# Batch weights of the second layer summed by VectorE inside the first layer's routed tiles; dense spans, first entry and bank waits rearranged

## The chip, the cores and the metric

The kernel runs on one core of a Trainium2 chip. The metric is the device time in microseconds (us) of one launch. The core has five engines that each run their own instruction stream and meet only through semaphores: TensorE (PE, with its weight loads PEld), VectorE (DVE), ScalarE (ACT), GpSimd (POOL) and SyncE (SP), which here issues nearly all transfers. All data is 32-bit float.

## The reference

Eight batches of 256 tokens with 256 channels pass two layers. Cut to what matters:

```python
# layer 0
h = x @ (W_base + 2 * sum_e cond[b,e] * Bs[e] @ As[e]).T + b_base      # one matrix for each batch b
xn = layernorm(h) * ln_g + ln_b
abel = gelu(xn @ aw1 + ab1) @ aw2 + ab2                                # dense, hidden width 1024
moe = sum over the 2 best of 6 experts of gate * (gelu(xn @ ew1 + eb1) @ ew2 + eb2)
nonabel = moe @ expm(g0) @ expm(g1) @ expm(g2) @ expm(g3)              # four 256x256 exponentials
gate = sigmoid([abel, nonabel] @ gc_w + gc_b)
x = x + h + abel * (1 - gate) + nonabel * gate
# layer 1
w_bot[b] = sum_g cond[b,g] * weight[g] * mask                          # one 256x256 matrix for each batch
c = x @ w_bot[b].T + bias
routed = sum over the 2 best of 14 experts of gate * silu(rmsnorm(c) * rw @ W1) @ W2
shared = sum over 2 experts that all rows pass                         # dense
x = x + routed + shared
```

The matrices `w_bot[b]` (eight sums of eight masked 256x256 matrices) depend on the inputs alone, so they can be made at any time before layer 1 begins.

## The kernel before, in words

Tokens are cut into 16 tiles of 128 rows (`NT`). Each engine's stream is written out by hand as a list of functions, in the same order of stages; there is no planner. `unrolled` writes the steps of a stage one by one; `pipeline` writes the first and last steps one by one and puts the others into a loop of two steps. In a step, tile `k - lag` is handled by each part of the work at its own lag, so several tiles are in flight. The order of an engine's work is the order of the code, and an instruction that waits holds everything behind it on its engine.

The stages, with the names that the text below uses:

1. **Layer 0's entry** (`prepare`, `layer0_weights`, `entry(0)`): eight batch matrices (`lora_product` on TensorE, `add_base` on VectorE), then one tile a step: row product (line 1516), a row addition with a running sum (line 1027), the negative mean (1029), a pass (x - mean) * ln_g (1030), the squares on ScalarE (781), variance and power on GpSimd, a last pass (989) and the transposes. Between them stand the squares of the four generators (`product`, line 1644, from step 6 on every other step) and eight dense chunks (`dense_chunk`, line 1612, at the steps of `CHUNK_STEP`) of the first block of 512 rows. `keep_awake` is a product of zeros.
2. **Routing**: VectorE ranks the experts; GpSimd scatters each row to its two places in a queue in HBM (line 704).
3. **Dense block 1 and the exponentials** on TensorE; VectorE forms the polynomials. Then two pair products (the rotation is their product).
4. **Layer 0's routed tiles** (`routed(0)`): 37 tiles of 128 queue rows. SP loads a queue tile, TensorE transposes it, multiplies it with the expert's first weights (the hidden product, line 1743) and, a step later, with the second ones (the answer, line 1758). VectorE copies the expert's first weights (1304), adds the hidden bias (1320) and the answer's bias (1331), each behind a read of the expert table into a register; ScalarE applies GELU; SP stores the answer. From step 2 to 5 SP also loads the weights and the mask of `w_bot` (lines 572, 573), and GpSimd multiplies them (716).
5. **Batch weights** (`masked_weights`): TensorE makes the rotation product and eight products with a 128x128 matrix `kron` that holds cond times an identity (line 1698); VectorE copies them out of PSUM, SP stores them to HBM (line 601) and loads them back as `w_bot`. Layer 1's first units are loaded behind the stores.
6. **Dense blocks 2 and 3** of layer 0 (lines 1791 and 1804, hidden products and outputs), while GpSimd gathers the answers (729).
7. **Layer 1's entry**, a dense block started in it, dense block 1, routed tiles (39, each shared by two experts), dense blocks 2 and 3, and the final sums: VectorE adds the gathered answers to all tiles and then the dense outputs of the last four. TensorE's outputs alternate between two banks of PSUM, so the third output of a block waits for VectorE's addition of the first.

The slots `units[:, 0:16]` (8 KB a partition each) hold generators, batch matrices and expert weights in turn; `ring` holds the rows of the entry, then `low_all`, then the copied first weights, then the dense hidden columns.

## Time and profile before

| | |
|---|---|
| time, median of 3 runs | 673.93 us (673.78 to 676.1) |
| profiled execution | 677.51 us, of which the span is 675.7 |
| TensorE busy | 647.5 us (96%), weight loads 504.3 (75%) |
| VectorE, ScalarE, GpSimd busy | 330.7 (49%), 253.1 (37%), 183.0 us (27%) |
| moved by DMA | 91.61 MB, 136 GB/s over the span |
| granted TensorE clock, mean | 0.990 of 2.4 GHz |

The span runs from the first instruction to the last. A busy share is an average over stages; what a stage waits for is read from the timeline of the engine that is nearly always busy, here TensorE, where a hole is shown as the idle time ahead of a piece of work with its releaser.

### The profile page before, as it was taken

The numbers are of one execution on the slowest core, as the hardware profiler recorded it, in microseconds if no ns is written. First come the engines' busy times: TensorE is split into PE (matmuls) and PEld (weight loads), VectorE is DVE, ScalarE is ACT, GpSimd is POOL, SyncE is SP. The second block draws the span as 40 slices with busy tenths as digits, with TensorE's granted clock in tenths as the row PEclk, the third lists the DMA queues.
The fourth block names the chain that finished last, engine by engine and source line by source line (L and its number), as shares of the span: only waits on it lengthen the run. The fifth ranks groups of instructions, "written<-read, shape, count | busy, mean of one in ns | idle before, by whom it ended". The sixth has DMA issues, their size and how long they took to land.

```text
span 675.7 us, 16959 instructions
## 1 busy us (share of the span) xinstructions
PE 647.5 (96%) x5671; PEld 504.3 (75%) x5672; DVE 330.7 (49%) x884; ACT 253.1 (37%) x507; POOL 183.0 (27%) x239
## 2 busy tenths in 40 slices
PE   7799999989999999999989999988999999999998
PEld 5575768778999999847578857477887788785756
DVE  5655795847444544334377756013444444341063
ACT  1355422122222222121316652214767766773120
POOL 2533387306000000077303324760000000002770
PEclk9999999999999999999999999997999999999999
DMA  8996533554222222178941042722222222212361
GB/s 321 390 395 194 174 108 119 178 210 134 70 70 69 70 70 76 42 202 300 396 180 43 2 188 80 263 99 58 66 70 62 62 66 75 68 47 64 101 189 52
DMA packets 57938, 91.61 MB, mean 136 GB/s; under 512 B 9520, under 2 KB 49072, under 8 KB 54576
## 3 DMA queue, kind: packets, MB, share of 16 engines
q1 hardware_dynamic: 51760, 74.39, 32.3%
q0 software_dynamic: 6144, 16.79, 7.8%
q8 instruction: 19, 0.31, 0.2%
q14 instruction: 15, 0.12, 0.1%
HBM read 58.65 MB, written 32.51 MB: 135 GB/s over the span
## 4 chain that ended last, share of the span: by engine, by line
PE 75%; POOL 9%; issue 4%; DMA 4%; DVE 4%; SPq 3%; ACT 0%; POOLq 0%; DVEq 0%; ACTq 0%
PE ps L1743 21%; PE ps L1761 10%; PE ps L1758 10%; PE ps L1804 7%; PE ps L1791 6%; PE ps L1448 6%; POOL queue L704 5%; PE ps L1644 4%; PE ps L1516 3%; POOL units L729 2%; PE ps L1612 2%; POOL z_all L729 2%; PE ps L1627 2%; PE ps L1551 2%; DMA units<-in_units 2%
## 5 line engine op out<-in xcount | busy, mean ns | idle before, releaser
L1743 PEld LDWEIGHTS ps<-z_all,ring 128*64 128x64 f32 (+1 forms) x3088 | 152.0, 151 | 10.4 <-issue 4.5
L1743 PE MATMUL ps<-z_all,ring 128*64 128x64 f32 (+1 forms) x3088 | 154.9, 236 | 2.3 <-DVE ring L1304 1.5
L729 POOL DMA_INDIRECT z_all<-answer,pos_i x32 | 31.0, 969 | 292.9 <-DMA answer<-z_all 283.7
L1791 PE MATMUL ps<-znt,units 128*128 (+1 forms) x192 | 83.7, 594 | 2.2 <-DVE units L1285 1.0
L1804 PE MATMUL ps<-units,ring 128*128 128x256 f32 x384 | 84.1, 379 | 0.1
L704 POOL DMA_INDIRECT queue<-z_all,pos_i x64 | 69.1, 1079 | 53.6 <-DVE units L1140 19.0
L1804 PEld LDWEIGHTS ps<-units,ring 128*128 128x128 f32 x384 | 72.9, 190 | 12.9 <-issue 2.9
L1761 PE MATMUL ps<-units,z_all 128*64 x312 | 73.8, 380 | 0.0
L1791 PEld LDWEIGHTS ps<-znt,units 128*128 128x128 f32 x192 | 36.2, 190 | 47.1 <-issue 46.0
L1758 PE MATMUL ps<-units,z_all 128*128 x296 | 70.3, 381 | 0.9 <-issue 0.9
L881 ACT ACTIVATE z_all<-z_all 128x512 f32<-128x512 f32 x37 | 23.3, 629 | 107.4 <-DVE z_all L1320 107.4
L1758 PEld LDWEIGHTS ps<-units,z_all 128*128 128x128 f32 x296 | 53.3, 190 | 7.4 <-issue 1.7
L1763 PE MATMUL ps<-z_all 128*64 128x256 f32 x236 | 57.4, 380 | 0.0
L873 ACT ACTIVATE ring<-units,col 128x512 f32 x78 | 51.9, 716 | 14.0 <-PE ps L1804 14.0
L1448 PE MATMUL ps<-con,z_all 128*128 128x128 f32 x248 | 45.7, 284 | 7.6 <-DMA z_all<-queue 5.6
L1761 PEld LDWEIGHTS ps<-units,z_all 128*64 128x64 f32 x312 | 39.7, 137 | 17.3 <-issue 0.4
L1333 DVE COPY z_all<-ps 128x256 f32<-128x256 f32 x39 | 16.6, 425 | 68.8 <-PE ps L1763 68.8
L1448 PEld LDWEIGHTS ps<-con,z_all 128*128 128x128 f32 x248 | 29.9, 143 | 24.8 <-issue 16.0
L1311 DVE TENSOR_SCALAR ring<-units,col 128x512 f32 x78 | 34.4, 483 | 19.5 <-issue 19.5
L886 ACT ACTIVATE z_all<-ps 128x512 f32<-128x512 f32 x39 | 23.3, 598 | 50.8 <-PE ps L1743 50.8
L1304 DVE COPY ring<-units 128x1024 f32 x37 | 31.3, 849 | 19.3 <-issue 19.2
L1353 DVE TENSOR_TENSOR res<-ps,res 128x256 f32<-128x256 f32 x16 | 6.7, 424 | 64.6 <-PE ps L1804 59.8
(191 smaller groups left out, 898.6 us busy)
## 6 DMA issues: line engine op xcount, KB each, us to landing
units<-in_units SPq DMA_DIRECT2D x24, 1024.0 KB, 10.2
z_all<-queue SPq DMA_DIRECT2D x76, 128.0 KB, 2.0
answer<-z_all SPq DMA_DIRECT2D x76, 128.0 KB, 1.7
queue<-units SPq DMA_DIRECT2D x1, 4992.0 KB, 16.6
queue<-ring SPq DMA_DIRECT2D x1, 4736.0 KB, 31.7
units<-in_x_cols SPq DMA_DIRECT2D x4, 512.0 KB, 9.2
res<-in_x_rows SPq DMA_DIRECT2D x4, 512.0 KB, 10.9
units<-in_w1c SPq DMA_DIRECT2D x4, 512.0 KB, 5.4
```

The source lines that it names most:

```text
L704: nc.gpsimd.indirect_dma_start(queue[l], bass.IndirectOffsetOnAxis(pos_i[:, k, t:t + 1].bitcast(U32), 0), z_all[:, t, :], None).then_inc(y ...
L729: nc.gpsimd.indirect_dma_start(to, None, answer[l], bass.IndirectOffsetOnAxis(pos_i[:, k, t:t + 1].bitcast(U32), 0)).then_inc(y.gather[t / ...
L873: i = nc.scalar.activation(q_w1[:, s, 1, k * HID:(k + 1) * HID], flat[:, bass.ds(at + k * HID, HID)], ACT.Copy, scale=rms_flat[:, bass.ds( ...
L1304: V.tensor_copy(q_w1[:, s, 0, :], flat[:, bass.ds(at, W2_AT)]).then_inc(y.w1, 1)
L1311: i = V.tensor_scalar(q_w1[:, s, 0, k * HID:(k + 1) * HID], flat[:, bass.ds(at + k * HID, HID)], rms_flat[:, bass.ds(at // (UNIT // KC) + ...
L1448: return nc.tensor.transpose(to, block, ident)
L1743: i = mm(ps[2 + s][to, c * P + a * SEG[l]:c * P + (a + 1) * SEG[l]], q_w1[:, s, a, at:at + SEG[l]], q_col[:, s, k, of], start=(k == 0), st ...
L1758: i = mm(ps[6 + s][:, 0:D], q_hidc[:, s, c, :], flat[:, bass.ds(at + W2_AT + c * D, D)], start=(c == 0), stop=(c == HC - 1))
L1761: mm(ps[6 + s][0:HALF, 0:D], q_hidc[:, s, c, 0:HALF], flat[:, bass.ds(w2_at + c * D, D)], start=(c == 0), stop=(c == HC - 1))
L1763: i = mm(ps[6 + s][HALF:P, 0:D], q_hidc[:, s, c, HALF:P], second_w2(s, c), start=(c == 0), stop=(c == HC - 1))
L1791: m = mm(ps[2 + c % 4][:, :], units[:, u, at:at + P], znt[:, k, bass.ds(i * BLK, BLK)], start=(k == 0), stop=(k == KC - 1))
L1804: m = mm(ps[6 + j % 2][:, 0:D], hid_col[:, c, j * P:(j + 1) * P], units[:, u, at:at + D], start=(c == 0), stop=(c == 2 * HC - 1))
```

## The change

Batch weights. `kron`, its eight products, their copies, the stores to HBM and the loads back are gone. SP loads the mask into two rows' place (16 loads, after the last normalised tile) and the weights (16 loads of 16 partitions, in step 1 of the routed tiles) so that a partition holds one input channel. GpSimd multiplies them in two pieces of 128x2048. The eight conds are spread over all partitions by one small product with ones. In steps 4 to 35 of layer 0's routed tiles VectorE adds two pieces of 128x512 a step into `w_bot`, which now has slots 4 and 5; VectorE's stream of that stage is written out in full instead of as a loop. The pair products move into step 1 and the rotation product into step 3 of the routed tiles.

Spans. Layer 1's dense work is cut into spans of 4, 4, 1, 3 and 4 tiles; the first three stand ahead of the routed tiles, where two blocks of 4 stood.

Layer 0's entry. Six warm-up products for four; the rows are loaded in two parts and the dense units ahead of the later inputs; the batch matrices use three banks, one matrix a step; the squares stand at steps 4, 6, 8, 10; two products of zeros go; VectorE's row addition stands first in the step and ScalarE makes the mean; the wait for the small constants moves to the first transposes.

Bank waits. The waits for all outputs or answers at the end of a stage are replaced by waits ahead of the first use of the banks.

```diff
-WARM_UP = 4
-DENSE_BEFORE = (2, 2)
+WARM_UP = 6
+DENSE_BEFORE = 2
+
+
+SPANS = ((0, 4), (4, 4), (8, 1), (9, 3), (12, 4))
+SPANS_BEFORE = 3
+TILES_BEFORE = sum(n for _, n in SPANS[:SPANS_BEFORE])
...
-        ROW_STEPS = (3, 1)
+        ROW_STEPS = (2, 1)
...
-        CHUNK_STEP = (7, 9, 11, 13, 15, 16, 17, 18)
-        WEFF_BANK = (3, 4, 5, 7)
+        CHUNK_STEP = (7, 9, 11, 12, 13, 15, 17, 18)
+        SQUARE_STEP = (4, 6, 8, 10)
+        WEFF_BANK = (3, 4, 7)
+        FIRST_ROWS = 3 * D
...
-            sp.dma_start(row[:, :], rows).then_inc(s_rows, 16)
+            sp.dma_start(row[:, 0:FIRST_ROWS], rows[:, 0:FIRST_ROWS]).then_inc(s_rows, 16)
...
+            for s in range(2):
+                sp.dma_start(units[:, 8 + s, :], units0[s]).then_inc(s_dense0, 16)
+            sp.dma_start(row[:, FIRST_ROWS:], rows[:, FIRST_ROWS:]).then_inc(s_more_rows, 16)
...
+            sp.wait_ge(L[0].norm, NT)
+            for tb in range(TBLOCKS):
+                k, at = divmod(tb * LANES, P)
+                sp.dma_start(masks[k][at:at + LANES, :], mask1c[0:LANES, tb * D:(tb + 1) * D]).then_inc(s_wc, 16)
...
+            def load_weights():
+
+                sp.wait_ge(s_prod, 3 * GENS)
+                sp.wait_ge(s_poly, POLY_CUBE)
+                by_lane = w1c.rearrange("(g l) (tb o) -> l tb g o", l=LANES, o=D)
+                for tb in range(TBLOCKS):
+                    k, at = divmod(tb * LANES, P)
+                    sp.dma_start(wfull[at:at + LANES, k, :, :], by_lane[:, tb, :, :]).then_inc(s_wc, 16)
...
+                    if l == 0 and st.i is None and st.k == 1:
+                        load_weights()
...
-            tb = WCHUNK // D
-            for q in range(NWCHUNK):
-                sp.wait_ge(s_wev, 2 * q + 2)
-                for b in range(B):
-                    sp.dma_start(
-                        wbot_dram[b].rearrange("(tb tl) o -> tl tb o", tl=LANES)[:, q * tb:(q + 1) * tb, :],
-                        mch[q][b * LANES:(b + 1) * LANES, :].rearrange("p (tb o) -> p tb o", tb=tb)
-                    ).then_inc(s_wst, 16)
-
...
-            sp.wait_ge(s_wst, 16 * B * NWCHUNK)
+            sp.wait_ge(s_wacc, B * B)
...
+                nc.gpsimd.tensor_tensor(shares[:, :, :], crep[:, :].unsqueeze(2).broadcast_to([P, B, B]),
+                                        ident[:, 0:P:LANES].unsqueeze(1).broadcast_to([P, B, B]), ALU.mult).then_inc(s_shares, 1)
+                pool.wait_ge(s_wc, 32 * TBLOCKS)
+                for k in range(KC):
+                    nc.gpsimd.tensor_tensor(wfull[:, k, :, :], wfull[:, k, :, :],
+                                            masks[k].unsqueeze(1).broadcast_to([P, B, D]), ALU.mult).then_inc(s_wmul, 1)
...
+                        if l == 0:
+                            nc.scalar.activation(neg_mean[:, s:s + 1], row_sum[:, s:s + 1], ACT.Copy, scale=-1.0 / D).then_inc(y.mean, 1)
+                            act.wait_ge(y.mean, t + 1)
...
+                    if l == 0 and st.has(0):
+                        s, t = st.slot(0), st.tile(0)
+                        stat.start(t)
+                        dve.wait_ge(y.cond_mm, t + 1)
+                        after(dve, y.sq, st, 0, 2)
+                        after(dve, s_res, st, 0, 2)
+                        stat.did(V.scalar_tensor_tensor(c_row[:, s, :], ps[t % 3][:, 0:D], 1.0, r("b_base"),
+                                                         ALU.mult, ALU.add, accum_out=row_sum[:, s:s + 1]))
...
+            def masked_weights(n):
+
+                first, g = n // B * 2, n % B
+                if n == 0:
+                    dve.wait_ge(s_rp, 3)
+                    dve.wait_ge(s_share, 1)
+                    dve.wait_ge(s_wmul, KC)
+                for a in range(2):
+                    b = first + a
+                    to, of, by = wbot[:, b, :, :], wfull[:, :, g, :], share[:, b * B + g:b * B + g + 1]
+                    if g == 0:
+                        V.tensor_scalar(to, of, by, None, ALU.mult).then_inc(s_wacc, 1)
+                    else:
+                        dve.wait_ge(s_wacc, 2 * (n - 1) + a + 1)
+                        V.scalar_tensor_tensor(to, of, by, to, ALU.mult, ALU.add).then_inc(s_wacc, 1)
 
             def routed(l):
...
+                    if l == 0 and st.i is None and st.k == W1_LAG:
+                        for j in range(2):
+                            dve.wait_ge(s_rp, j + 1)
+                            V.tensor_copy(PU_[:, j, :, :].rearrange("p k c -> p (k c)"), ps[6 + j][:, :]).then_inc(s_rc, 1)
+                        dve.wait_ge(s_sharemm, 1)
+                        V.tensor_copy(share[:, :], ps[4][:, 0:B * B]).then_inc(s_share, 1)
+                    if l == 0 and st.k == WACC_FIRST:
+                        rotation()
...
+                    if l == 0 and 0 <= st.k - WACC_FIRST < B * B // 2:
+                        masked_weights(st.k - WACC_FIRST)
+
+                if l == 0:
+                    unrolled(PAIRS[0], STORE_LAG, step)
+                else:
+                    pipeline(dve, PAIRS[l], STORE_LAG, step)
...
+            for t in range(TILES_BEFORE):
+                add_dense(t)
             routed(1)
-            for i in range(DENSE_BEFORE[1], NBLK - 1):
...
+                    if g == LATER[1]:
+                        pe.wait_ge(L[0].doc, 1 + GROUP * DENSE_BEFORE)
...
+            def rotation_pairs(turns):
 
                 pe.wait_ge(s_sqtc, GENS * turns + 2)
                 product(ps[6], A_[:, 1], AT_[:, 0]).then_inc(s_rp, 1)
                 pe.wait_ge(s_sqtc, GENS * turns + GENS)
                 product(ps[7], AT_[:, 2], A_[:, 3]).then_inc(s_rp, 1)
-
-            def masked_weights():
-                pe.wait_ge(s_kron, 1)
...
-            def masked_weights():
-                pe.wait_ge(s_kron, 1)
-                pe.wait_ge(L[0].oc, PAIRS[0])
-                product(ps[7], PU_[:, 0], PU_[:, 1]).then_inc(s_rp, 1)
-                for q in range(NWCHUNK):
-                    pe.wait_ge(s_wmul, q + 1)
-                    for a in range(2):
-                        if q == NWCHUNK - 1 and a == 1:
-                            pe.wait_ge(s_rc, 3)
-                        mm(ps[2 * q + a][:, :], kron, wch[q][:, a * 512:(a + 1) * 512], start=True, stop=True
-                           ).then_inc(s_wmm, 1)
-                pe.wait_ge(s_wev, 2 * NWCHUNK)
-
...
+                    if l == 0 and st.i is None and st.k == OUT_LAG:
+                        product(ps[5], PU_[:, 0], PU_[:, 1]).then_inc(s_rp, 1)
...
-                pe.wait_ge(y.oc, PAIRS[l])
...
+                    if after_routed:
+                        pe.wait_ge(y.oc, PAIRS[0])
...
-                pe.wait_ge(y.doc, 1 + 4 * (blocks[-1] + 1))
+            def span(index):
+
+                y = L[1]
+                first, n = SPANS[index]
+                for c in range(2 * HC):
+                    if c >= 4:
+                        pe.wait_ge(y.da, 2 * HC * index + c - 3)
+                    for k in range(KC):
+                        at = k * HID + (c % HC) * P
+                        m = mm(ps[2 + c % 4][:, 0:n * P], units[:, DENSE_SLOT[1] + c // HC, at:at + P],
+                               znt[:, k, first * P:(first + n) * P], start=(k == 0), stop=(k == KC - 1))
+                    m.then_inc(y.dh, 1)
+                if index >= SPANS_BEFORE:
+                    pe.wait_ge(y.oc, PAIRS[1])
+                for j in range(n):
+
+                    pe.wait_ge(y.doc, first + j)
+                    for c in range(2 * HC):
+                        if j == 0:
+                            pe.wait_ge(y.da, 2 * HC * index + c + 1)
+                        at = W2_AT + (c % HC) * D
+                        m = mm(ps[6 + (first + j) % 2][:, 0:D], hid_col[:, c, j * P:(j + 1) * P],
+                               units[:, DENSE_SLOT[1] + c // HC, at:at + D], start=(c == 0), stop=(c == 2 * HC - 1))
+                    m.then_inc(y.do, 1)
 
             layer0_weights()
```

VectorE's order inside a layer 0 routed tile. Before, the part from the weight copy (`ring<-units`) over the hidden bias (`eb_col`) to the answer's bias:

```order
L1304 COPY ring<-units 128x1024
L1317 TENSOR_LOAD table
L1317 ISA x2
L1320 ISA
L1320 TENSOR_TENSOR z_all<-ps,eb_col 128x512
L1326 TENSOR_LOAD table
L1326 ISA x2
L1331 ISA
L1331 TENSOR_TENSOR z_all<-ps,z_all 128x256
```

And the same part of VectorE's stream now (`units<-units,top` is `w_bot` with one cond of one batch):

```order
L1329 COPY ring<-units 128x1024
L1350 TENSOR_LOAD table
L1350 ISA x2
L1353 ISA
L1353 TENSOR_TENSOR z_all<-ps,eb_col 128x512
L1359 TENSOR_LOAD table
L1359 ISA x2
L1364 ISA
L1364 TENSOR_TENSOR z_all<-ps,z_all 128x256
L1310 SCALAR_TENSOR_TENSOR units<-units,top 128x512 x2
```

Two operations are added at the end of a tile's part; the next tile's weight copy stands behind them.

TensorE's order at the end of layer 0's routed tiles, where the last answer product (`units,z_all`) is followed by the rotation, kron and dense hidden products (`znt`), before:

```order
L1758 MATMUL ps<-units,z_all 128x256
L1644 MATMUL ps<-units 128x256 x4
L1698 MATMUL ps<-units 128x512 x8
L1811 UNCONDITIONAL_BRANCH
L1811 ISA
L1791 MATMUL ps<-znt,units 128x512
```

and now:

```order
L1789 MATMUL ps<-units,z_all 128x256
L1840 UNCONDITIONAL_BRANCH
L1840 ISA
L1819 MATMUL ps<-znt,units 128x512
L1819 ISA
L1819 MATMUL ps<-znt,units 128x512 x7
```

The dense hidden products follow the last answer directly; the kron products are nowhere else, and the rotation product stands behind the first answer.

TensorE's order ahead of layer 1's routed tiles, from the outputs of dense block 0 over a dense block (`znt,units`, then `units,ring`) to the transposes of queue tiles and the first hidden product (64x64), before:

```order
L1597 MATMUL ps<-units 128x256 x32
L1791 MATMUL ps<-znt,units 128x512 x16
L1804 MATMUL ps<-units,ring 128x256 x32
L1448 MATMUL ps<-con,z_all 128x128 x6
L1743 MATMUL ps<-z_all,ring 64x64 x32
```

and now:

```order
L1631 MATMUL ps<-units 128x256 x32
L1852 MATMUL ps<-znt,units 128x512 x16
L1864 MATMUL ps<-units,ring 128x256 x32
L1852 MATMUL ps<-znt,units 128x128 x16
L1864 MATMUL ps<-units,ring 128x256 x8
L1481 MATMUL ps<-con,z_all 128x128 x6
L1770 MATMUL ps<-z_all,ring 64x64 x32
```

One tile's 16 hidden products and 8 output products stand between the block and the transposes.

## Rows read from the trace of the kernel before

**Rows 1.** TensorE's timeline, entry: start, duration, work, [idle ahead <- releaser], us.
```profile
10.01 1.13 PE L1516 MATMUL ps<-units 128*128 128x256 f32 x4 [2.31 <-DMA col<-in_cols]
...
31.23 2.77 PE L1612 MATMUL ps<-znt,units 128*128 128x512 f32 x4 [2.28 <-DMA units<-in_units]
...
64.95 7.17 PE L1627 MATMUL ps<-units 128*128 128x256 f32 x32 [0.34 <-DVE small_i L1191]
```

**Rows 2.** Chain that ended last, entry: start and duration in us, what.
```profile
38.04 0.87 PE ps L1516 x4
38.91 1.72 PE ps L1612 x4
```

**Rows 3.** Table by stretch: length, busy PE, PEld, DVE, ACT, POOL, granted clock.
```profile
31.00:36.00 5.00, 4.76 (x12) 2.86 (x13) 0.18 (x1) 0.37 (x1) 0.90 (x2) 0.66 1.02 426
...
460.20:467.00 6.80, 6.80 (x135) 6.63 (x136) 1.54 (x4) 3.03 (x5) 0.00 (x0) 0.59 0.09 22
```

**Rows 4.** VectorE's timeline, entry.
```profile
18.18 1.28 DVE L957 TENSOR_TENSOR units<-ps,units 128x512 f32<-128x512 f32 x2
...
20.47 0.42 DVE L1027 SCALAR_TENSOR_TENSOR ring<-ps,row 128x256 f32<-128x256 f32 x1 [0.21 <-DVE z_all L989]
...
21.13 0.48 DVE L1030 SCALAR_TENSOR_TENSOR ring<-ring,neg_mean,row 128x256 f32<-128x256 f32 x1
```

**Rows 5.** Chain that ended last, layer 0's routed tiles.
```profile
137.42 3.59 PE ps L1644 x16
...
150.09 1.78 PE ps L1743 x16
...
174.24 1.78 PE ps L1743 x16
...
263.80 1.78 PE ps L1743 x16
```

**Rows 6.** VectorE's timeline, routed tiles, while GpSimd masks.
```profile
163.57 2.87 DVE L1304 COPY ring<-units 128x1024 f32 x1 [0.60 <-issue]
166.36 0.68 DVE L1320 TENSOR_TENSOR z_all<-ps,eb_col 128x512 f32<-128x512 f32 x1
...
167.29 1.91 DVE L1304 COPY ring<-units 128x1024 f32 x1
```

**Rows 7.** VectorE's groups by form, 60 to 300 us: count, busy us, mean ns.
```profile
L1216 DVE SCALAR_TENSOR_TENSOR units<-units 128x512 f32<-128x512 f32 x24 | 14.8, 681 | 0.0
```

**Rows 8.** SP's queue, timeline: start and duration of the issues.
```profile
130.21 11.36 SPq L584 DMA_DIRECT2D z_all<-queue  x3
...
289.07 15.52 SPq L601 DMA_DIRECT2D wbot<-units  x32
```

**Rows 9.** The page's transfers: count, size of each, median us to landing.
```profile
z_all<-queue SPq DMA_DIRECT2D x76, 128.0 KB, 2.0
...
wbot<-units SPq DMA_DIRECT2D x32, 64.0 KB, 2.9
```

**Rows 10.** GpSimd's timeline, routed tiles.
```profile
158.46 10.19 POOL L716 TENSOR_TENSOR units<-units 128x1024 f32<-128x1024 f32 x4 [16.26 <-DMA units<-in_mask1c]
```

**Rows 11.** TensorE's timeline, end of layer 0's routed tiles.
```profile
280.13 3.79 PE L1758 MATMUL ps<-units,z_all 128*128 x16
...
294.44 13.99 PE L1791 MATMUL ps<-znt,units 128*128 x32 [0.98 <-DVE units L1285]
```

**Rows 12.** TensorE's timeline, start of layer 1's routed tiles.
```profile
456.75 1.13 PE L1448 MATMUL ps<-con,z_all 128*128 128x128 f32 x4 [3.59 <-DMA z_all<-queue]
459.60 0.69 PE L1448 MATMUL ps<-con,z_all 128*128 128x128 f32 x2 [1.72 <-DMA z_all<-queue]
460.22 6.46 PE L1743 MATMUL ps<-z_all,ring 128*64 128x64 f32 x128
```

**Rows 13.** VectorE's timeline, the tail.
```profile
661.69 0.48 DVE L1411 SCALAR_TENSOR_TENSOR res<-z_all,gate_w,res 128x256 f32<-128x256 f32 x1 [5.12 <-DMA units<-answer,pos_i]
...
665.36 0.93 DVE L1353 TENSOR_TENSOR res<-ps,res 128x256 f32<-128x256 f32 x2
```

241 lines of the change are left out of this document (108 added, 133 removed).

## The prediction

> **What bounds the kernel now.** I read the page's busy line first (in the table above), then TensorE's timeline for its holes, then who fills them. TensorE is busy 96% of the span; the 28 idle us and a few slow stretches are all that waiting can cost, the rest is its own work. The holes lie in four places. (1) Layer 0's entry, up to 64.95: 2.31 us for the small constants and 2.28 us for the dense weights [rows 1]. After the second the granted clock is 0.66, a mixture of the 1.2 and 2.4 GHz levels [rows 3], and a dense chunk takes 2.77 us instead of 1.72 [rows 1, 2]. (2) The start of layer 0's routed tiles. (3) Their end, 283.92 to 294.44: the rotation product, the batch-weight products and two waits [rows 11]. (4) Ahead of layer 1's routed tiles, 453.2 to 460.2, where the queue rows land late [rows 12]. The tail is not TensorE's: VectorE waits until 661.69 for gathered answers, and its last additions follow at 665.36 [rows 13]. The profiled execution took 677.51 us (span 675.7 and 1.8 around it), 3.6 us above the median of the runs, 673.93. I sum against it and take the sum off the median.
>
> **Term 1, end of layer 0's routed tiles: 10.5 us gone.** The last answer products end at 280.13 + 3.79 = 283.92, the dense block starts at 294.44 [rows 11]. The eight products with the kron matrix leave TensorE, the rotation product moves into the tiles (it is in term 3), and the wait for the last copied answers now stands ahead of the dense outputs, half a block later, where it is long over. Nothing is late in its place: the dense hidden products need only transposed rows and units loaded long before. The 32 stores of the batch weights and their reloads go too [rows 9]. Range 9.8 (if a copy of about 0.7 us stays ahead) to 10.5.
>
> **Term 2, the sums on VectorE: hidden.** Each of 32 steps gets two operations of 128x512, SBUF to SBUF; the nearest row is 0.681 us [rows 7]. A tile has 3.73 us, (263.80 - 174.24) / 24 [rows 5]. VectorE now spends on it a weight copy of 0.69 us (undisturbed, in the timeline), a bias addition of 0.68 and an answer addition of about 0.42; with 1.36 that is 3.15. The reads of the expert table that stand ahead of each cost nothing while VectorE is behind: after the copy that ends near 166.4, bias, answer and the next copy all start by 167.29, without a hole [rows 6]. Behind the two sums are queued the next weight copy, which TensorE needs more than a tile later, and the next bias addition, about 0.5 us late against a slack of one answer and one hidden product, 3.5 us. I take 0; if the reads were not hidden this is the slow rival below.
>
> **Term 3, the start of the routed tiles: 1 us gained, between 3 gained and 8 lost (17 at the very worst).** Before, the pair products start at 137.42, tile 2's hidden product at 150.09 and tile 8's at 174.24, 1.76 us more than six tiles of 3.73 [rows 5]: SP loads weights and masks between queue tiles, and GpSimd's masking, 10.19 us [rows 10], holds VectorE's copies (2.87 us instead of 0.69 [rows 6]). After, the pairs stand behind two transposes, so the first hidden product starts near 141.3. But SP issues 16 loads of 128 KB behind queue tile 1, from about 131 [rows 8], and queue tile 2 stands behind them. If T is when these have landed, TensorE transposes tile 2 at T at the earliest, then does a hidden product, an answer and the rotation product, and reaches tile 2's hidden product at T + 5.8. Against 150.09 + 1.76 the difference is T - 146.1. SP issues one in 15.52 / 32 = 0.49 us [rows 8], so T is 141 at best; then GpSimd's two pieces of 5.1 us catch a copy, and the difference is 0. (The gain of 3 is T = 143.) The nearest transfers over 16 partitions are the stores of 64 KB, 32 issued in 15.5 us and landing after 2.9 [rows 8, 9]: at least 135 GB/s, so 2 MB in 15.5 us and T = 149. A queue tile of 128 KB lands in 2.0 us [rows 9]; 16 of these one after the other would make T = 163. I take 145, between the issue's pace and the stores', the nearest row. The sums' own wait for the masks (T + 10.2) falls at the end of VectorE's fifth step, where TensorE has work until about T + 13.
> The Trainium skill, "SBUF — State Buffer", "Door 1: The DMA port swizzle", says that a transfer over partitions 0 to 15 reaches 4 of 16 ports, 104 GB/s measured, and its section on issuing two DMAs that transfers over different partitions serialise. By it T would be an estimated 153 and this term 7 lost. The stores above moved faster than that, which speaks against full serialising, though they read SBUF where these write it.
>
> **Term 4, layer 0's entry: 5.5 us, between 3 and 8.** Shorter first rows, a wait for the constants moved from the first product to the first transpose, and dense weights ahead of later inputs: by the sizes of the loads 7.4 MB instead of 9.9 MB precede the end of the second dense unit, whose landing at 31.2 [rows 1] moves to about 24. The first dense chunk then waits for the steps, not the load. A VectorE step is the row addition 0.42 and its accumulator 0.08, two passes over the row of 0.48 each, one base addition 0.64 [rows 4] and gaps, 2.3 us; TensorE's is two products of 0.87 [rows 2] and transposes, 1.95, plus 1.8 (half of 3.59, [rows 5]) where a square falls. From a first row addition near 10 that puts the first chunk at 28.3, not 31.23, at full clock. From there TensorE has 29.2 us of work (8 chunks of 1.72, 8 row products of 0.87, 2 squares, transposes, logits) and perhaps 2 us of waits near steps 14 to 17, where the square's norms stand ahead of a tile's last pass and no chunk covers them: end 59.5 instead of 64.95. The mean on ScalarE costs some 0.3 us in place of 0.15, but lies beside VectorE's pass over an earlier tile. Two more warm-up products cost up to 1.1 us, which is inside. Ceiling: the two holes, the slow clock (31.23 to 36.1 holds 2.9 us of work, 2 us), two dropped products and waits for rows, about 8.
> Another 0.5 us: the first transposes of the exponentials no longer wait for the dense outputs (bounds 0 and 0.5).
>
> **Term 5, the dense spans: 3.8 us lost, between 0.4 and 6.6.** One tile (3.5 us hidden, 3.5 us out) now fills the hole from 453.2. But rows that were transposed at 456.75 wait until 460.2, and queue tile 2 is loaded only behind tile 0's transposes: 2.6 us, as in the rows [rows 12]. The hidden product starts near 463.3 instead of 460.22. What comes back is clock: now the first two take 6.46 us [rows 12] at a granted 0.59 [rows 3]; at 2.4 GHz they take 3.7. End 467.0 to 469.7 against 466.68; I take 1.5 lost. The 7 us taken off the end are not got back, since the last two outputs wait for VectorE's addition at 665.36, behind the gathers [rows 13], which start with the last routed answer as before. TensorE then stands idle for nearly 8 us and may run its last two outputs partly at 1.2 GHz: 2 us lost after 31.23, 2.7 after 460; I take 2.3.
>
> **Sum.** -10.5 + 0 - 1 - 5.5 - 0.5 + 3.8 = -13.7: 663.8 for the profiled execution, 660.2 for the median.
>
> **Rivals.**
> The 16 loads move one after the other, each for some 1.5 us, half way between 0.97 (128 KB at the stores' rate) and 2.0 (a queue tile by itself): T near 154, 9 us worse than taken, 669. For it: loads and queue tiles share SP's queue. Against: the stores' rate. The skill's rule above leads the same way.
> The entry keeps its pace, because the step chain through ScalarE and GpSimd, not the loads, sets it: 5 us worse, 665. For: VectorE's steps of over 2 us. Against: 4.6 us of waiting for loads.
> Slower than before: VectorE sets the routed pace. Place: the 32 steps with sums. If the table reads and their gaps of some 0.4 us each are not hidden, a step is 3.15 + 1.25 = 4.4 us, and 32 x 0.7 = 21 us are added: 682. It decides the sign from 4.16 us a step (13.7 / 32 above 3.73). For: such gaps stand in the steady state of the timeline. Against: the backlog rows, where they vanish [rows 6].
> The change does less than it says, if the sums outlast the routed tiles or hold layer 1's weight loads: the 10.5 us shrink to between 0 and 2, 669 to 671.
>
> **How the numbers follow.** Forecast 0.60; serialised loads 0.12; entry's pace 0.12; VectorE's pace 0.09; less than it says 0.07. The likeliest gives 660.2, with its own range from 652 (the favourable bounds) to 669. The range to hold 8 in 10 is 651.5 to 672, which takes in the second, the third and the last. About 0.5% (3.4 us) is what a measurement tells from no change. Faster by more than that (under 670.6): the forecast, the next two, part of the last, 0.81. Within: 0.10. Slower: 0.09.
>
> **What would show it.** No kron products and no hole ahead of layer 0's dense block; the routed pace at 3.73 with VectorE's sums after each answer; tile 2's transposes waiting for a queue load near 145; the first dense chunk near 28 at a granted clock of 1.0; a hole of 2 to 3 us ahead of layer 1's first hidden product and one of some 8 us ahead of the last two outputs. A pace over 3.8, or TensorE waiting for VectorE's bias in each tile, would make the prediction wrong; so would a tail that ends before the gathers let it.

## The result, and the profile after

The changed kernel takes 672.79 us (median of 20 runs, 669.65 to 675.42); the kernel before took 675.54 us beside it (20 runs, 673.71 to 678.22). The ratio is 0.9957, 95% interval 0.9945 to 0.997: faster by 0.43%, or 2.75 us, where 13.7 us had been forecast. The time lies 0.8 us above the range that was given, 651.5 to 672. Profile against profile the span fell by 5.0 us, from 675.7 to 670.7. Those 5.0 us can be followed stage by stage; what lies between 5.0 and 2.75 is taken up behind the experiments.

The page's busy lines of the changed kernel (busy us, share of the span, instructions):

```profile
span 670.7 us, 16875 instructions
PE 641.8 (96%) x5689; PEld 508.1 (76%) x5690; DVE 353.7 (53%) x925; ACT 258.6 (39%) x531; POOL 176.5 (26%) x237
```

TensorE is busy 5.7 us less (647.5 before), VectorE 23 us more. TensorE's idle is about as large as before (28.9 us for 28.2): it has moved. TensorE's timeline shows where. First the entry (start us, us, engine, line, operation, count, idle ahead in brackets), to be held against [rows 1]:

```profile
28.55 1.88 PE L1646 MATMUL ps<-znt,units 128*128 128x512 f32 x4
...
60.61 3.72 PE L1661 MATMUL ps<-units 128*128 128x256 f32 x16 [0.34 <-DVE small_i L1210]
```

The first dense chunk starts without a wait and at full clock, 1.88 us in place of 2.77; the entry ends 4.34 us earlier (the second row is cut off where the view ends; its start is what counts). Next the start and the end of layer 0's routed tiles, against [rows 5] and [rows 11]; L1481 are transposes of queue tiles, L1770 hidden products, L1789 answers, L1678 the pair and rotation products:

```profile
134.65 0.44 PE L1481 MATMUL ps<-con,z_all 128*128 128x128 f32 x2 [0.32 <-DMA z_all<-queue]
134.93 3.62 PE L1678 MATMUL ps<-units 128*128 128x256 f32 x16
138.38 0.33 PE L1727 MATMUL ps<-top,con 128*128 128x64 f32 x2
138.55 2.00 PE L1770 MATMUL ps<-z_all,ring 128*128 128x128 f32 x16
145.61 0.69 PE L1481 MATMUL ps<-con,z_all 128*128 128x128 f32 x2 [5.06 <-DMA z_all<-queue]
146.10 3.62 PE L1770 MATMUL ps<-z_all,ring 128*128 128x128 f32 x16
149.51 0.63 PE L1481 MATMUL ps<-con,z_all 128*128 128x128 f32 x2
149.94 2.29 PE L1789 MATMUL ps<-units,z_all 128*128 x8
152.07 1.89 PE L1678 MATMUL ps<-units 128*128 128x256 f32 x8
153.79 1.95 PE L1770 MATMUL ps<-z_all,ring 128*128 128x128 f32 x16
...
282.64 3.79 PE L1789 MATMUL ps<-units,z_all 128*128 x16
286.27 13.90 PE L1819 MATMUL ps<-znt,units 128*128 x32
```

Two things are to be seen. At the end of the stage the 10.5 us of [rows 11] are gone: the dense block follows the last answer directly. At its start TensorE stands 5.06 us for queue tile 2, and then works slowly: the hidden product of 146.10 takes 3.62 us, that of 153.79 takes 1.95. The stretch of the weight loads, the idle and the time behind it, each with its length, the busy time of PE, PEld, DVE, ACT and POOL, the granted clock, the busy share of the DMA engines (it adds up the times of packets, so it can pass 1) and GB/s:

```profile
134.00:141.00 7.00, 6.24 (x38) 5.40 (x38) 2.99 (x6) 0.74 (x2) 0.00 (x0) 1.00 1.15 168
...
140.50:145.60 5.10, 0.05 (x1) 0.00 (x0) 1.39 (x2) 0.63 (x1) 0.27 (x1) 0.83 0.77 130
145.60:152.00 6.40, 6.39 (x28) 6.10 (x29) 0.69 (x1) 1.26 (x3) 6.40 (x2) 0.60 0.06 20
```

SP's own rows name what queue tile 2 (the first of the last row's three) stands behind, the 16 loads of the batch weights:

```profile
126.82 8.46 SPq L587 DMA_DIRECT2D units<-in_w1c  x16
135.33 11.34 SPq L598 DMA_DIRECT2D z_all<-queue  x3
```

What moved in the meantime is shown by the rate of all transfers, in 40 slices of 0.8 us from 118 us on:

```profile
GB/s 0 123 102 430 430 225 0 0 0 0 113 133 420 379 369 370 166 163 160 161 161 159 163 165 165 168 178 175 175 179 184 173 99 24 6 0 59 105 0 0
```

From 126.0 to 130.8 us 1.43 MB move, mostly at 369 to 420 GB/s. Ahead of the weight loads on SP's queue stand the second expert unit (1.05 MB, issued at 125.4) and queue tiles 0 and 1 (0.26 MB), and these fill most of it. From 130.8 to 143.6 the rate is 159 to 184 GB/s: 2.16 MB in 12.8 us, about the 2.1 MB of the weight loads. So the loads, though issued from 126.82 on, moved almost wholly from 130.8 on.

From tile 2 on the pace of the tiles is 3.73 us, and VectorE's rows of one tile show the two sums (L1310) between an answer's addition and the next copies, with 0.78 us to spare:

```profile
203.03 0.42 DVE L1364 TENSOR_TENSOR z_all<-ps,z_all 128x256 f32<-128x256 f32 x1 [0.78 <-PE ps L1789]
203.37 1.41 DVE L1310 SCALAR_TENSOR_TENSOR units<-units,top 128x512 f32<-128x512 f32 x2
204.69 0.69 DVE L1329 COPY ring<-units 128x1024 f32 x1
205.30 0.68 DVE L1353 TENSOR_TENSOR z_all<-ps,eb_col 128x512 f32<-128x512 f32 x1
```

Layer 1's routed tiles begin behind the brought-forward tile (128x128 chunks and its outputs), against [rows 12]; and the last outputs, which [rows 13] bounded from VectorE's side:

```profile
445.57 3.73 PE L1852 MATMUL ps<-znt,units 128*128 128x128 f32 x32
449.14 3.62 PE L1864 MATMUL ps<-units,ring 128*128 128x256 f32 x16
452.60 0.60 PE L1481 MATMUL ps<-con,z_all 128*128 128x128 f32 x4
455.03 0.44 PE L1481 MATMUL ps<-con,z_all 128*128 128x128 f32 x2 [1.83 <-DMA z_all<-queue]
455.40 4.21 PE L1770 MATMUL ps<-z_all,ring 128*64 128x64 f32 x128
...
643.96 7.07 PE L1864 MATMUL ps<-units,ring 128*128 128x256 f32 x32
659.07 8.97 PE L1864 MATMUL ps<-units,ring 128*128 128x256 f32 x32 [8.04 <-DVE res L1391]
```

The hole of [rows 12] is filled and the first two hidden products are faster (4.21 us for 6.46), but a new hole of 8.04 us stands in the tail, and the outputs behind it take 8.97 us where those ahead of it take 7.07.

### The profile page after: what moved, and what is told of

It reads as the page before. It is cut to its first block and busy times, and to the rows that moved or that the text cites. A ratio compares the mean times of both kernels' runs of the same rounds, so it can differ in the third digit from the quotient of the medians.

```text
span 670.7 us, 16875 instructions
## 1 busy us (share of the span) xinstructions
PE 641.8 (96%) x5689; PEld 508.1 (76%) x5690; DVE 353.7 (53%) x925; ACT 258.6 (39%) x531; POOL 176.5 (26%) x237
## 5 line engine op out<-in xcount | busy, mean ns | idle before, releaser
L1770 PEld LDWEIGHTS ps<-z_all,ring 128*64 128x64 f32 (+1 forms) x3088 | 151.4, 149 | 7.6 <-issue 3.4
L1770 PE MATMUL ps<-z_all,ring 128*64 128x64 f32 (+1 forms) x3088 | 154.2, 234 | 0.0
L704 POOL DMA_INDIRECT queue<-z_all,pos_i x64 | 63.9, 998 | 53.3 <-issue 18.9
L1789 PE MATMUL ps<-units,z_all 128*128 x296 | 70.5, 382 | 0.1
L1789 PEld LDWEIGHTS ps<-units,z_all 128*128 128x128 f32 x296 | 53.7, 192 | 6.5 <-issue 0.7
L1481 PE MATMUL ps<-con,z_all 128*128 128x128 f32 x248 | 45.7, 283 | 10.8 <-DMA z_all<-queue 8.1
L1864 PE MATMUL ps<-units,ring 128*128 128x256 f32 x192 | 44.2, 391 | 8.0 <-DVE res L1391 8.0
L1481 PEld LDWEIGHTS ps<-con,z_all 128*128 128x128 f32 x248 | 29.9, 143 | 27.5 <-issue 13.4
L1852 PE MATMUL ps<-znt,units 128*128 128x512 f32 (+2 forms) x128 | 42.2, 488 | 0.5 <-DVE res L1391 0.5
L1833 PE MATMUL ps<-units,ring 128*128 128x256 f32 x192 | 41.9, 379 | 0.0
L1819 PE MATMUL ps<-znt,units 128*128 (+1 forms) x96 | 41.7, 592 | 0.0
## 6 DMA issues: line engine op xcount, KB each, us to landing
units<-in_x_cols SPq DMA_DIRECT2D x4, 512.0 KB, 10.7
res<-in_x_rows SPq DMA_DIRECT2D x4, 512.0 KB, 13.7
```

What stands on the lines that cost most here:

```text
L704: nc.gpsimd.indirect_dma_start(queue[l], bass.IndirectOffsetOnAxis(pos_i[:, k, t:t + 1].bitcast(U32), 0), z_all[:, t, :], None).then_inc(y ...
L1481: return nc.tensor.transpose(to, block, ident)
L1770: i = mm(ps[2 + s][to, c * P + a * SEG[l]:c * P + (a + 1) * SEG[l]], q_w1[:, s, a, at:at + SEG[l]], q_col[:, s, k, of], start=(k == 0), st ...
L1789: i = mm(ps[6 + s][:, 0:D], q_hidc[:, s, c, :], flat[:, bass.ds(at + W2_AT + c * D, D)], start=(c == 0), stop=(c == HC - 1))
L1819: m = mm(ps[2 + c % 4][:, :], units[:, u, at:at + P], znt[:, k, bass.ds(i * BLK, BLK)], start=(k == 0), stop=(k == KC - 1))
L1833: m = mm(ps[6 + j % 2][:, 0:D], hid_col[:, c, j * P:(j + 1) * P], units[:, u, at:at + D], start=(c == 0), stop=(c == 2 * HC - 1))
```

## The experiments

All but the last are edits of the changed kernel. Ratios are to the kernel before, measured beside it. T(n), H(n) and OUT(n) are the transposes, the hidden product and the answer of queue tile n, counted from 0.

**The width of the weight loads.**

```diff
-                by_lane = w1c.rearrange("(g l) (tb o) -> l tb g o", l=LANES, o=D)
-                for tb in range(TBLOCKS):
-                    k, at = divmod(tb * LANES, P)
-                    sp.dma_start(wfull[at:at + LANES, k, :, :], by_lane[:, tb, :, :]).then_inc(s_wc, 16)
+                by_lane = w1c.rearrange("(g l) (k tb o) -> g k tb l o", l=LANES, k=KC, o=D)
+                for k in range(KC):
+                    for g in range(B):
+                        sp.dma_start(wfull[:, k, g, :], by_lane[g, k]).then_inc(s_wc, 16)
```

> Only the 16 loads of the batch weights are changed: the same 2 MB in the same 1 KB pieces and at the same place on SP, but each load now writes all 128 partitions (one batch entry of one half) instead of 16 partitions (all entries of one lane block). Theory P (the loads are slow because each writes 16 partitions; queue tile 2 stands behind them and lands at 145.6): the loads move at the rate of the units loads beside them (about 420 GB/s against 165), queue tile 2 lands before 140, TensorE's idle of 5.06 us ahead of T(2) is gone, and with it the slow clock behind it (H(1) 3.62 us falls to 1.95): about 7 us less than the changed kernel, some 666 us, ratio to the kernel before 0.985. Rival S (the loads are slow because of their 1 KB pieces, whatever the partitions): rate stays at 165 GB/s, the idle stays at 5 us, ratio 0.996 as for the changed kernel. Rival Q (the idle comes from queue tile 2's own round trip): loads get faster, idle stays above 3 us.

Measured: 667.22 us, ratio 0.9875 (0.9852 to 0.9898). The same stretch of engine windows, then TensorE:

```profile
134.00:141.00 7.00, 5.55 (x35) 4.94 (x34) 3.88 (x7) 1.57 (x4) 0.00 (x0) 1.00 0.60 206
...
141.54 0.44 PE L1481 MATMUL ps<-con,z_all 128*128 128x128 f32 x2 [1.99 <-DMA z_all<-queue]
141.82 1.95 PE L1770 MATMUL ps<-z_all,ring 128*128 128x128 f32 x16
```

The rate in slices of 0.8 us from 118 us on, as above:

```profile
GB/s 92 338 410 420 51 0 0 20 0 123 328 430 380 334 220 188 188 189 191 192 193 192 189 193 195 328 195 193 140 6 0 154 10 0 0 0 159 163 6 0
```

The idle falls from 5.06 to 1.99 us, the clock stays at 1.00 and the hidden product takes 1.95 us: the time came out as theory P had it, the rate did not. The wide loads move at 188 to 195 GB/s (the 206 of the window and the slice of 328 hold a queue tile as well), not at 420, so some 15% faster than the narrow ones; what changes more is the DMA engines' busy share, 0.60 in the window in place of 1.15. Piece size and place on SP are alike, so this comes from the partitions, or from the pieces that a load has for each of them, one in place of eight; the two were not separated. SP takes 0.60 us to issue a wide load (0.43 for a narrow one), but the rate stays at 193 to 195 after SP's last issue, at 136.5, so the issue alone does not hold it there. What does was not found; rival S, the pieces of 1 KB, is not excluded for this part. The Trainium skill, "SBUF — State Buffer", "Door 1: The DMA port swizzle", has loads over few partitions slower, with 104 GB/s measured for partitions 0 to 15. The direction agrees here; the 159 to 184 GB/s of the narrow loads lie above that figure, and the measurement decides.

**The loads issued earlier, narrow.** SP issues 8 of the 16 behind the first expert unit and ahead of the second:

```diff
...
-            for s in range(6, 8):
-                sp.wait_ge(s_poly, (POLY_WITH_G, POLY_LOW)[s - 6])
-                sp.dma_start(units[:, 8 + s, :], units0[s]).then_inc(s_units0, 16)
...
+            sp.wait_ge(s_poly, POLY_WITH_G)
+            sp.dma_start(units[:, 14, :], units0[6]).then_inc(s_units0, 16)
+            load_weights(0, 8)
+            sp.wait_ge(s_poly, POLY_LOW)
+            sp.dma_start(units[:, 15, :], units0[7]).then_inc(s_units0, 16)
...
-                        load_weights()
+                        load_weights(8, TBLOCKS)
```

> The changed kernel with the first 8 of the 16 narrow loads of the batch weights (16 partitions each, as they are) issued earlier: behind the first expert unit (118.2) and ahead of the second one, in a stretch in which SP waits for VectorE's polynomial; the other 8 stay behind queue tile 1. Theory O (queue tile 2 waits for whatever of the loads is still ahead of it, so the order on the queue and the loads' rate of 165 GB/s together made the loss): half the bytes, some 6 us of transfers, leave the place ahead of queue tile 2, which lands near 139 to 140, T(2) waits under 1 us, the clock stays up, H(2) follows some 7 us earlier: 666 us, ratio 0.985, as much as with the wide loads. Rival W (only the width of the loads matters, the early ones merely hold up the second unit and queue tiles 0 and 1): T(0) starts 3 us or more later than 133.9 and the ratio stays at 0.992 or above.

Measured: 672.73 us, ratio 0.9951 (0.993 to 0.9973), no gain over the changed kernel. TensorE and VectorE:

```profile
135.95 1.45 PE L1484 MATMUL ps<-con,z_all 128*128 128x128 f32 x4 [4.09 <-DMA z_all<-queue]
...
147.39 2.94 PE L1773 MATMUL ps<-z_all,ring 128*128 128x128 f32 x16 [2.24 <-DVE ring L1332]
...
143.85 3.39 DVE L1332 COPY ring<-units 128x1024 f32 x1
```

The wait moved from queue tile 2 to tile 0, which now stands behind the narrow loads and the second unit. The products behind the wait are slow: the pair products take 5.73 us in place of 3.62. Then GpSimd's masking, which came earlier (142.18 to 151.62), ran beside a copy that TensorE needed, and the copy took 3.39 us in place of 0.69. Theory O erred in counting the transfers as gone: on one queue they were only ahead of another tile, as rival W has it (tile 0's transposes start at 135.95, 2 us later than in the changed kernel; W had 3 or more). W's other half, that only the width matters, falls with the next run.

**The loads dealt out, narrow.** Three behind each queue tile over steps 1 to 6; the sums begin in step 9:

```diff
-                    if l == 0 and st.i is None and st.k == 1:
-                        load_weights()
+                    if l == 0 and st.i is None and 1 <= st.k <= 6:
+                        load_weights(3 * st.k - 3, min(3 * st.k, TBLOCKS))
...
-        WACC_FIRST = 4
+        WACC_FIRST = 9
```

> The changed kernel with the same 16 narrow loads (16 partitions each) dealt out over six steps of layer 0's routed tiles, three behind each queue tile, instead of all 16 behind queue tile 1; the sums on VectorE start in step 9 instead of step 4. Theory N (narrow loads cost only what stands behind them on the queue: three of them, 384 KB at some 150 GB/s, are 2.6 us, less than a tile of 3.73 us): no wait for a queue tile over 1 us in the first tiles, clock at full, some 6 to 7 us less than the changed kernel, 666 us, ratio 0.986. Rival D (narrow loads disturb every queue tile they run beside, or the sums that now end in the last step hold layer 1's weight loads): ratio 0.992 or above.

Measured: 664.4 us, ratio 0.9819 (0.9794 to 0.9844); more than expected. TensorE:

```profile
139.49 0.38 PE L1481 MATMUL ps<-con,z_all 128*128 128x128 f32 x2
139.71 1.95 PE L1770 MATMUL ps<-z_all,ring 128*128 128x128 f32 x16
...
145.17 1.95 PE L1770 MATMUL ps<-z_all,ring 128*128 128x128 f32 x16
...
274.63 3.57 PE L1789 MATMUL ps<-units,z_all 128*128 x15
278.04 13.90 PE L1819 MATMUL ps<-znt,units 128*128 x32
```

Queue tile 2 is there without a wait, and the dense block starts 8.2 us earlier than in the changed kernel. In the whole stage TensorE waits 1.0 us for queue tiles, and all of it for tiles 0 and 1. So in this kernel three narrow loads ahead of a queue tile cost TensorE nothing that can be seen: width and order are two cures of one fault.

**The clock behind the wait.** Products of zeros in the idle ahead of T(2):

```diff
+                    if l == 0 and st.i is None and st.k == 2:
+                        for _ in range(20):
+                            mm(ps[5][:, 0:D], zeros[:, 0:P], zeros, start=True, stop=True)
```

> Twenty products of zeros into a free bank are added on TensorE between H(0) and T(2) of layer 0's routed tiles, some 4.5 us of work in the idle of 5.06 us; no wait is removed. Theory C (the idle's second price is the clock: H(1) takes 3.62 us in place of 1.95, and OUT(0) and the rotation's product are stretched too): T(2) still starts near 145.6, H(1) takes 2.0 us, H(2) starts some 2 us earlier than 153.79, and the kernel is 2 us shorter than the changed one: 671 us, ratio 0.993. Rival M (these rows are slow for another reason, the masking on GpSimd which runs in the same 9 us, or the loads): H(1) stays at 3.6 us and the ratio at 0.996 or above.

Measured: 671.83 us, ratio 0.9934 (0.991 to 0.9959). TensorE, and the window behind:

```profile
139.84 8.80 PE L1775 MATMUL ps<-ring 128*128 128x256 f32 x40
148.47 0.38 PE L1481 MATMUL ps<-con,z_all 128*128 128x128 f32 x2
148.69 1.95 PE L1770 MATMUL ps<-z_all,ring 128*128 128x128 f32 x16
...
154.15 1.95 PE L1770 MATMUL ps<-z_all,ring 128*128 128x128 f32 x16
...
145.60:152.00 6.40, 6.40 (x42) 5.83 (x41) 0.69 (x1) 0.87 (x2) 6.40 (x2) 1.00 0.08 23
```

The zeros took 8.8 us, not 4.5, and overran the wait. Still, from T(2) to H(2) it is 154.15 - 148.47 = 5.68 us against 153.79 - 145.61 = 8.18: with TensorE kept busy the granted clock is 1.00 in place of 0.60 and 2.5 us are saved, while GpSimd masks just as long (6.40 us in the window). That shows theory C in the rows, against rival M. The gain went into the overrun (H(2) starts at 154.15, not earlier than 153.79), so the total, whose interval overlaps the changed kernel's, tells nothing of it.

**The sums.** 56 of 64 operations left out, so that only the `g == 0` operation remains and `w_bot` holds one of its eight terms:

> 56 of VectorE's 64 operations of the batch-weight sums in layer 0's routed tiles are left out (only the first entry of each sum stays, so layer 1's conditioned weights are incomplete); the loads, the masks and everything else stay. Theory H (the sums are hidden beside TensorE): the routed pace stays at 3.73 us a tile and the time at that of the changed kernel, 672.8 us, ratio 0.996, within 1 us. Rival V (VectorE's sums are part of the lost gain, by holding copies that TensorE needs or the weights of layer 1): the ratio falls to 0.990 or below.

Measured: 672.5 us, ratio 0.9962 (0.9943 to 0.998). Busy times (PE, PEld, DVE, ACT, POOL) in 100 us of the routed tiles, of the changed kernel and of this one:

```profile
180.00:280.00 100.00, 100.00 (x700) 94.48 (x698) 76.88 (x133) 23.90 (x54) 0.00 (x0) 1.00 0.23 69
```

```profile
180.00:280.00 100.00, 100.00 (x698) 94.43 (x697) 50.38 (x87) 24.03 (x54) 0.00 (x0) 1.00 0.23 69
```

VectorE loses 26 us of work and TensorE's stream does not change. The sums are hidden, as theory H has it.

**Layer 0's dense units loaded late again.**

```diff
-            for s in range(2):
-                sp.dma_start(units[:, 8 + s, :], units0[s]).then_inc(s_dense0, 16)
             sp.dma_start(row[:, FIRST_ROWS:], rows[:, FIRST_ROWS:]).then_inc(s_more_rows, 16)
             for g in range(2, NGROUPS):
...
+            for s in range(2):
+                sp.dma_start(units[:, 8 + s, :], units0[s]).then_inc(s_dense0, 16)
```

> The changed kernel with layer 0's two dense units loaded behind the other inputs again, as in the kernel before; the shorter first rows, the later wait for the constants and the other entry edits stay. Theory L (the early place of these 2 MB is what moved the first dense chunk from 31.23 to 28.55): the first chunk waits for the units until about 30 to 31, and with the slow clock behind that wait the end of the entry moves from 60.61 to 63 or later: 2.5 to 4 us more than the changed kernel, 676 us, ratio 1.000. Rival K (the step chain sets the first chunk, the loads have slack): within 1 us of the changed kernel, ratio 0.996.

Measured: 677.85 us, ratio 1.0041 (1.0023 to 1.0059). TensorE:

```profile
31.54 2.89 PE L1646 MATMUL ps<-znt,units 128*128 128x512 f32 x4 [3.61 <-DMA units<-in_units]
...
65.39 4.80 PE L1661 MATMUL ps<-units 128*128 128x256 f32 x21 [0.34 <-DVE small_i L1210]
```

The wait and the slow chunk of [rows 1] are back, and the entry ends at 65.39, 4.8 us later than in the changed kernel and no earlier than before. Theory L holds: without the early place of these 2 MB nothing is left of the entry's gain.

**The spans put back.** `SPANS = ((0, 4), (4, 4), (8, 4), (12, 4))`, `SPANS_BEFORE = 2`:

> Only the order of layer 1's dense spans is put back (four spans of four tiles, two ahead of the routed tiles); the rest is the changed kernel. By the traces the spans bring tile 8 forward, 7.03 us of TensorE, and pay with the idle of 8.04 us ahead of the last two outputs and with their slow clock (8.97 us in place of 7.1); the start of the routed tiles is 0.5 us worse. Theory: undoing them gives some 2 to 3 us back, 670 us, ratio 0.992, with TensorE busy without a hole from the end of the routed tiles to the end. Rival G (the span is worth its price, since it keeps the clock up at the start of the routed tiles, H(0) and H(1) 4.21 us in place of 6.46): undoing it loses 2 us or more, ratio 0.999 or above.

Measured: 670.78 us, ratio 0.9929 (0.9903 to 0.9956), 667.1 us of span against 670.7. TensorE at the start of layer 1's routed tiles, and in the tail:

```profile
451.02 6.24 PE L1770 MATMUL ps<-z_all,ring 128*64 128x64 f32 x128
...
657.20 7.17 PE L1864 MATMUL ps<-units,ring 128*128 128x256 f32 x32 [1.64 <-DVE res L1391]
```

As expected, but for a hole of 1.64 us that remains. As the tail stood, the spans cost about 2 us by the medians and 3.6 by the two profiles; the interval overlaps the changed kernel's (0.9945 to 0.997), so the size is loose.

**The tail's order.** VectorE frees the banks of tiles 12 and 13 before it waits for the last gathered rows; SP's stores follow that order:

```diff
...
-                    if t < NT - GROUP:
+                    if t < NT - 2:
                         sp.wait_ge(s_fin, (t + 1) * FINAL_STEPS)
...
             for t in range(NT - GROUP):
                 final(t, True)
-            for t in range(NT - GROUP, NT):
-                final(t, False)
-            for t in range(NT - GROUP, NT):
+            for t in range(NT - GROUP, NT - 2):
+                add_dense(t)
+            for t in range(NT - GROUP, NT):
+                final(t, t < NT - 2)
+            for t in range(NT - 2, NT):
                 dve.wait_ge(s_fin, (t + 1) * FINAL_STEPS)
                 add_dense(t)
```

> The changed kernel with one order on VectorE altered: the dense sums of tiles 12 and 13 are taken ahead of the final sums of tiles 12 to 15, instead of behind them; the stores follow. Theory: TensorE's idle of 8.04 us ahead of its last two outputs is only a bank that VectorE frees late, since VectorE stands in the wait for the gathered rows (6.63 us to 654.93). With the two sums taken first the outputs start near 651 and take 7.1 us at full clock; the end is then set by the gathered rows: 654.93 + eight final sums (3.7) + two dense sums (0.8) + store (2.1) = 661.5 of span, 9 us less: 664 us, ratio 0.983. Rival E (the end is set by the gather and VectorE's sums, so the bank does not matter): within 2 us of the changed kernel, ratio 0.993 or above.

Measured: 663.99 us, ratio 0.9827 (0.9801 to 0.9854). TensorE, then VectorE:

```profile
643.88 13.98 PE L1866 MATMUL ps<-units,ring 128*128 128x256 f32 x64
...
650.99 0.42 DVE L1391 TENSOR_TENSOR res<-ps,res 128x256 f32<-128x256 f32 x1 [2.90 <-PE ps L1866]
654.08 0.48 DVE L1445 SCALAR_TENSOR_TENSOR res<-z_all,gate_w,res 128x256 f32<-128x256 f32 x1 [2.67 <-DMA units<-answer,pos_i]
```

The last four tiles' outputs run in one piece, and what ends last is the gather, VectorE's final sums and the store: the hole was a bank that VectorE held.

**Both, the mended tail with the spans put back.** The two edits above together.

> The kernel with the tail's order mended (dense sums of tiles 12 and 13 ahead of the last final sums), with layer 1's spans put back to four of four tiles, two of them ahead of the routed tiles. Theory X (the spans' gain of 7.03 us was real and was lost only to the idle of 8.04 us in the tail): with the idle mended, undoing the spans costs what it gave, so this kernel is 4 to 6 us slower than with spans and the mended tail: 669 us, ratio 0.990, with TensorE busy without a hole to its last output. Rival Y (the spans are worth little either way): within 2 us of the mended tail, ratio 0.985 or below.

Measured: 667.78 us, ratio 0.9864 (0.9841 to 0.9888), against 0.9827 with the spans: 2.5 us by the ratios, 6.6 by the spans of the two profiles (667.4 and 660.8), of which 1.75 lie in queue tile 2, which TensorE got later in this one (147.25 against 145.50). TensorE has no hole to its last output. The direction is theory X's; the medians leave the size between the two theories.

**A version from these.** Wide loads, the first half early, with the mended tail:

> Three of the mended places together: the batch weights in loads over 128 partitions, the first half of them issued ahead of the second expert unit, and VectorE's dense sums of tiles 12 and 13 ahead of the last final sums. Theory: T(2) no longer waits (1.99 us left with wide loads alone), so the routed tiles start some 7.5 us earlier than in the changed kernel, and the tail gives its 8.8 us (672.8 to 664.0) on top, since the gather starts from the end of the routed tiles and moves with them: 656.5 us, ratio 0.972. Rival A (the two gains do not add, since the earlier gather or the stores become the bound): 660 us or more, ratio 0.977 or above.

Measured: 655.54 us, ratio 0.9731 (0.9695 to 0.9767); TensorE takes up queue tile 2 at 138.90 without a wait. And the dealt-out narrow loads with the mended tail:

> The narrow loads dealt out over six steps, and the tail's order mended, in one kernel (loads stay over 16 partitions). Theory: the two gains add as they did with the wide loads: 0.982 for the spread loads, less the 0.013 by which the mended tail stood below the changed kernel, is a ratio of 0.969, 655 us; the first tiles run without a wait over 1 us as in the spread kernel, and TensorE has no hole in the tail. Rival: wide loads are still the better form, since they do not run beside the queue tiles: ratio 0.975 or above against 0.973 for wide loads with the mended tail.

Measured: 655.32 us, ratio 0.9693 (0.9671 to 0.9715). The gains add; this kernel is 3% below the kernel before, with the change's own parts and two orders mended. Narrow loads that are dealt out do as well as wide ones of which half go early.

**The kernel before once more.**

> The kernel before once more, for a second profile. Theory R (the profiled execution of before that the sum rests on was a long one, about 2 us over the median, so the difference of two profiles, 5.0 us, and that of the medians, 2.75, differ by the run and not by the change): the second profile's span is 673 to 674.5, the difference to 675.7 lies in a few waits ahead of 140 us where loads land, and the routed and dense stretches are the same to 0.3 us. Rival T (the profiling itself lengthens the kernel before): the second profile is at 675.5 or more again.

Measured: span 676.2, 678.01 us. Its rows agree with the first profile: the wait for the dense units is 2.23 us (2.28 in [rows 1]), the first dense chunk starts at 31.48 (31.23). So the profile that the sum rests on was no odd one, against theory R. But 678.01 is one execution, and the timed runs beside it had a median of 677.29 (674.29 to 678.18), so theory T is not shown either.

## Why the prediction went wrong, step by step

Differences of the two profiles, cumulative at points that both kernels pass, and what each stage adds:

| stage | point, after - before | cumulative | stage | forecast |
|---|---|---|---|---|
| entry, exponentials (term 4) | 60.61 - 64.95 | -4.3 | -4.3 | -6.0 |
| routed tiles of layer 0 (terms 2, 3) | (282.64 + 3.79) - 283.92 | +2.5 | +6.8 | -1 |
| their end (term 1) | 286.27 - 294.44 | -8.2 | -10.7 | -10.5 |
| dense blocks, layer 1's entry | 445.57 - (456.75 - 3.59) | -7.6 | +0.6 | 0 |
| spans and tail (term 5) | 670.7 - 675.7 | -5.0 | +2.6 | +3.8 |

**Term 1 held.** No kron products, no hole.

**Term 2 held.** The pace is 3.73 us (in VectorE's rows 206.76 - 203.03) with two sums of 0.7 us in each tile; without them nothing changes. The rival in which VectorE sets the pace is out.

**Term 3 is the step that failed**, by 7.8 of the 8.7 us that are missing. The place was named rightly (queue tile 2 behind the 16 loads, "T - 146.1"), but T, the time at which they have landed, was taken as 145 and came at 145.61 in a kernel that was 4.3 us ahead: 149.9 on the scale of the sum. That is 5 us. (The list of what would show it has "near 145"; that the trace has the same figure is chance, as the two are on different scales.) The prediction counted the transfers from their first issue, at 131, which is right (126.82 + 4.34 = 131.2). But they moved only from 130.8, or 135.1 on that scale, when the second expert unit ahead of them was through: 4 us for which the term has nothing. Then they took 12.8 us and about 2 us to the transpose, where T = 145 leaves 14 us for both, so the rate was nearly right. The trace of the kernel before has the unit in the same place: its last two units, issued at 122.6 and 129.8, landed 5.3 to 6.0 us after their issue. The stores' row gave 149, which is near, but by chance: it has a lower rate (135 GB/s) and no wait behind the unit. That the unit is what held them is read from the order on the queue and the bytes moved; no run took it away. (The rule of the Trainium skill, "SBUF — State Buffer", "Door 1: The DMA port swizzle", led to an estimated 153; what was measured lies 3 us below.)

The second part of the miss is a price that was not in the term at all: behind the idle the granted clock is 0.60, and T to tile 2's hidden product took 8.18 us in place of 5.8, that is 2.4 us. The same price had been read off [rows 3] and put into terms 4 and 5, but not here, where the change made a new idle. With the loads dealt out the term measures what had been forecast: the last answer ends at 278.20, 5.7 us ahead of before, of which 4.9 come from the stages ahead of it (the pair products' place is reached at 132.35, where before has 137.27): 0.8 us gained, where 1 had been forecast. The rival of serialised loads (T near 154, 669 us), given 0.12, had the direction; its mechanism was not seen either, as the loads took 0.8 us each (12.8 / 16) and not 1.5.

**Term 4** had its mechanism right and its size 1.7 us too large, the half microsecond at the exponentials included. The first chunk stands at 28.55 (28.3 forecast) at full clock, and undoing the load order alone gives back all of the gain. From there to the end it took 32.06 us, not 31.2: TensorE was busy 30.06 of them, where 29.2 had been counted, and waited 2.0, as forecast. The half microsecond showed at the first transposes of the exponentials (102.52 for 107.55, 5.0 us ahead) and was lost again in waits for VectorE: their last product starts 4.4 us ahead (124.12 for 128.50).

**Layer 1's entry** was left out of the sum and costs 0.6 us. TensorE waits there for ScalarE in one piece, 1.79 us ahead of the first rows, where before it waited 0.52 for VectorE and 1.06 for ScalarE. The wait itself costs next to nothing more; but behind it the granted clock is 0.59 from 345.3 to 349.5 us, where the same place before has 1.00, and a product of 1.13 us takes 2.08.

**Term 5** was right in both places and too dear at the first: the first two hidden products end 7.1 us earlier than before (455.40 + 4.21 against 460.22 + 6.46 of [rows 12]), where 7.6 had been gained up to there: 0.5 us lost, not 1.5. In the tail the hole is 8.04 us ("nearly 8") and the slow clock costs 8.97 - 7.07 = 1.9 us (2.3 forecast). The prediction took the hole as set by the gathers. The mended tail shows that it hung on the order of VectorE's own work, which put the additions that free the banks behind its wait for the gathered rows.

**The base.** The sum was made against a profile at 677.51 us and taken off a median of 673.93 from three runs. The median of 20 runs of the same kernel is 675.54, so 1.6 us of the distance from 660.2 to 672.79 are the base and not the change. The profiles differ by 5.0 us and the medians by 2.75, since the profile of the kernel before lies 2.0 us above its median (677.51 against 675.54) and that of the changed kernel 0.25 below (672.54 against 672.79). In which stretch the 2.0 us lie was not found; single executions of either kernel stand up to 3.1 us from its median. One thing that varies from run to run is the landing of queue tile 2: in the five profiles that share this stretch of code TensorE takes it up at 145.47, 145.50, 145.61, 146.53 and 147.25.

## What to carry to other kernels

A transfer that is added to a queue is paid for by whatever stands behind it there, and it waits for whatever stands ahead. Find the next transfer that an engine needs, count all the bytes ahead of it from the time at which they can move, not only from their issue, and deal the added ones out so that they fit between two such needs. To each new idle of TensorE add the slow stretch behind it: 2.4 us behind 5.06 us of idle and 1.9 behind 8.04 in this case. And where a hole in the tail is blamed on a late gather, look whether the releaser named by the trace is an instruction that only stands behind that wait and could stand ahead of it.

## What was not expected of the hardware

The same 2 MB in the same 1 KB pieces moved at 159 to 184 GB/s when each load wrote 16 partitions and at 188 to 195 when each wrote 128, a small gain; but the DMA engines' busy share fell from 1.15 to 0.60 (134 to 141 us), and the wide form had a queue tile beside it in that time. Issuing a load took SP 0.43 us in the narrow form and 0.60 in the wide one.
